# Attention on one core: value matmuls in pairs of key tiles, the denominators' reciprocal by way of DRAM, rings that run on over unit seams

### What is the reference?

```python
q = (x @ Wq.T).reshape(b, t, h_kv, g, d).transpose(0, 2, 3, 1, 4)   # g = 4 query heads for each kv head
k = (x @ Wk.T).reshape(b, t, h_kv, d).transpose(0, 2, 1, 3)
v = (x @ Wv.T).reshape(b, t, h_kv, d).transpose(0, 2, 1, 3)
att = jnp.einsum('bhgqd,bhkd->bhgqk', q, k) / scale                 # scale = sqrt(32)
att = jax.nn.softmax(att, axis=-1)
y = jnp.einsum('bhgqk,bhkd->bhgqd', att, v)
y = y.transpose(0, 3, 1, 2, 4).reshape(b, t, e)
return y @ Wo.T + bo
```

### What was edited?

The value matmuls of two key tiles are issued together in even tiles, behind the third transposed score tile, instead of four in each tile behind the second; the denominators move to even tiles (10, 12, 14, then 0, 2, 4 of the next unit). The four plain score matmuls of a tile alternate with the transposed ones. The transpose of the maxima stands directly ahead of the value block of tile 14. The rings of banks run on over unit seams, without the repeated bank at the end of a unit. The reciprocal of the denominators was eight 128x64 operations in PSUM on VectorE; now ScalarE copies the bank out, one row for each head goes through DRAM to 128x16, VectorE takes one reciprocal, and it goes back through DRAM and is broadcast; the product with y moves from VectorE to GpSimd. The last unit keeps the old way.

```diff
...
     NTURN = GH * (NB // P) * (T // NB)
-    NT1 = NTURN + 2
+    NT1 = NTURN + 1
     NSM = 3
     NST = 3
-    TQ = 4
+    TQ = 6
...
-    DEN_AHEAD = (13, 14, 15)
-    DEN_LATE = (0, 1, 2)
+    DEN_AHEAD = (10, 12, 14)
+    DEN_LATE = (0, 2, 4)
     RP = 8
-    RECIP_AT = 4
+    DEN_COPY = 4
+    RECIP_AT = 8
+    Y_AFTER = 3
+    DW = GH * NB // P
     TSTEP = 14
     PER = NTURN // KT
     LEAD = KT - TSTEP + 1
...
-        def bank(i):
-
-
-            return 1 if i == NX - 1 else i % NST
-
-        def since(i):
...
-            n = 1
-            while bank((i - n) % NX) != bank(i):
-                n += 1
-            return n
+        def order(u, c):
+
+            return 0 if is_first(u) else c % BODY or BODY
+
+        def bank(u, c, i):
+
+            return (order(u, c) + i) % NST
+
+        def since(c, i):
+
+            return 2 if c % BODY == 1 and i < 2 else NST
 
         def turns(k):
 
@@ -548,25 +558,33 @@
         def is_first(u):
             return isinstance(u, int) and u == 0
 
-        def place(q, first):
-
-            return q if first or q >= TQ else q - 2
+        def event(q):
+
+            return q if q < TQ else q + 1
 
         def nth_turn(u, q):
-            return u * NT1 + place(q, is_first(u))
-
...
+        def ring(u, c, e):
+
+            return (2 * order(u, c) - 2 * (order(u, c) > 0) - 2 * (order(u, c) > BODY // 2) + e) % NSM
+
+        def ring_wait(n, c, e):
+
+            return n + 1 + (1 if c % BODY in (1, BODY // 2 + 1) and e < 2 else 0)
...
+            def spread(v):
+                return v.rearrange("h (a w) -> (h a) w", w=DW)
+
+            def den_trip(u, c):
+
+                sp.wait_ge(den_copied, u + 2)
+                sp.dma_start(den_dram[0, c % 2], den_row[0:P:DH, :]
+                             ).then_inc(den_stored, 16)
+                sp.wait_ge(den_stored, 32 + u * 16)
+                sp.dma_start(den_in[:], spread(den_dram[0, c % 2])).then_inc(den_loaded, 16)
+                sp.wait_ge(rden_done, u + 1)
+                sp.dma_start(spread(den_dram[1, c % 2]), rden[:]).then_inc(rden_stored, 16)
+                sp.wait_ge(rden_stored, 32 + u * 16)
+                sp.wait_ge(y_done, 2 + u)
+                for h in range(GH):
+                    sp.dma_start(rden_b[h * DH:(h + 1) * DH, :],
+                                 den_dram[1, c % 2, h:h + 1, :].broadcast_to([DH, NB])).then_inc(rden_loaded, 16)
 
...
+                if not is_first(u):
+                    den_trip(u - 1, (c - 1) % BODY)
+                    store_y(u - 1, (c - 1) % BODY, g if c % QB else g - 1)
                 if not beyond(u, 1):
                     store_max(u + 1, c + 1)
-                if not is_first(u):
-                    store_y(u - 1, (c - 1) % BODY, g if c % QB else g - 1)
 
...
+            def y_out(u, c):
+
+                pool.wait_ge(rden_loaded, 16 * GH + u * 16 * GH)
+                pool.wait_ge(y_copied, u + 1)
+                pool.wait_ge(y_stored, 16 + u * 16)
+                nc.gpsimd.tensor_tensor(yo[c % 2][:], ysb[c % 2][:], rden_b[:], ALU.mult).then_inc(y_done, 1)
+
             def unit(u, c, g):
                 for j in range(PAIRS):
                     pair(u, j)
...
+            def copy_den(u):
+
+                act.wait_ge(den_done, 2 * ND + u * ND)
+                act.wait_ge(den_stored, 16 + u * 16)
+                nc.scalar.copy(den_row[:], dp[:]).then_inc(den_copied, 1)
 
             def unit(u, c, g):
                 for k in range(KT):
...
-                        nc.scalar.activation(pr[k % NP][:, h * NB:(h + 1) * NB], stp[bank(GH * k + h)][:],
+                        nc.scalar.activation(pr[k % NP][:, h * NB:(h + 1) * NB], stp[bank(u, c, GH * k + h)][:],
                                              ACT.Exp, scale=INV_SQRT_DH).then_inc(exp_done, 1)
-                        if k == 0 and h == 1 and not is_first(u):
+                        if k == 0 and h == GH - 2 and not is_first(u):
                             copy_y(u - 1, c - 1)
+                        if k == DEN_COPY and h == GH - 2 and not is_first(u):
+                            copy_den(u - 1)
 
...
+            def recip(u):
+                v.wait_ge(den_loaded, 16 + u * 16)
+                v.wait_ge(rden_stored, 16 + u * 16)
+                nc.vector.reciprocal(rden[:], den_in[:]).then_inc(rden_done, 1)
...
-                        if i == 1 and not is_first(u):
-                            if RECIP_AT <= k < RECIP_AT + RP:
-                                recip(u - 1, k - RECIP_AT)
-                            if k == RECIP_AT + RP:
-                                y_out(u - 1, c - 1)
+                        if i == 1 and k == RECIP_AT and not is_first(u):
+                            recip(u - 1)
...
 
                     if k == 0:
                         pe.wait_ge(m_stored, 32 + u * 32)
+                    transposing = k == TSTEP and not beyond(u, 1)
                     scores_t(u, c, k, 0)
-                    if k == TSTEP and not beyond(u, 1):
-                        transpose_max(u + 1, (c + 1) % BODY)
                     ahead_turn()
                     scores_t(u, c, k, 1)
-                    if k > 0:
-                        by_v(u, c, g, k - 1)
-                    elif not is_first(u):
-                        by_v(u - 1, (c - 1) % BODY, g, KT - 1)
-                    if k in DEN_AHEAD:
-                        denominators(u, DEN_AHEAD.index(k))
-                    if k in DEN_LATE and not is_first(u):
-                        denominators(u - 1, len(DEN_AHEAD) + DEN_LATE.index(k))
+                    ahead_turn()
                     scores_t(u, c, k, 2)
+                    if transposing:
+                        transpose_max(u + 1, (c + 1) % BODY)
+                    else:
+                        ahead_turn()
+                    if k % 2 == 0:
+                        for b in (2, 1):
+                            if k > 0:
+                                by_v(u, c, g, k - b)
+                            elif not is_first(u):
+                                by_v(u - 1, (c - 1) % BODY, g, KT - b)
+                        if k in DEN_AHEAD:
+                            denominators(u, DEN_AHEAD.index(k))
+                        if k in DEN_LATE and not is_first(u):
+                            denominators(u - 1, len(DEN_AHEAD) + DEN_LATE.index(k))
                     ahead_turn()
                     scores_t(u, c, k, 3)
-                    ahead_turn()
-                    ahead_turn()
+                    if transposing:
+                        ahead_turn()
 
...
```

More of the change, by code:

```diff
@@ L447, in _, with stage_attention @@
                     ins.then_inc(v_acc, 1)
-def stage_attention(nc, ctx, q_dram, k_dram, v_dram, y_dram, ident, wo_t, wo_raw, wo_loaded):
+def stage_attention(nc, ctx, q_dram, k_dram, v_dram, y_dram, den_dram, ident, wo_t, wo_raw, wo_loaded):
     NU = HKV * QB
@@ L499, in stage_attention @@
         yo = [sb(f"y_out{i}", [P, NB]) for i in range(2)]
+        den_row = sb("den_rows", [P, NB])
+        den_in = sb("den_spread", [P, DW])
+        rden = sb("rden_spread", [P, DW])
+        rden_b = sb("rden_rows", [P, NB])
         stp = [pb(f"scores_T{i}") for i in range(NST)]
@@ L511, in stage_attention @@
         const_done = sem("consts_done")
+        den_copied, den_stored, den_loaded = sem("den_copied"), sem("den_stored"), sem("den_loaded")
+        rden_stored, rden_loaded = sem("rden_stored"), sem("rden_loaded")
+        last_rden, last_y = sem("last_rden_done"), sem("last_y_done")
         rmax_done, rden_done = sem("row_max_done"), sem("rden_done")
@@ L549, in is_first, with turn_buffer, transpose_buffer, steps_done @@
             return isinstance(u, int) and u == 0
-        def place(q, first):
-            return q if first or q >= TQ else q - 2
+        def event(q):
+            return q if q < TQ else q + 1
         def nth_turn(u, q):
-            return u * NT1 + place(q, is_first(u))
-        def place_T(u):
-            return NTURN if beyond(u, 1) else NT1 + TQ - 2
+            return u * NT1 + event(q)
         def nth_transpose(u):
[L563 to L569, removed]
+            return (u + 1) * NT1 + (0 if beyond(u, 1) else TQ)
+        def ring(u, c, e):
+            return (2 * order(u, c) - 2 * (order(u, c) > 0) - 2 * (order(u, c) > BODY // 2) + e) % NSM
+        def ring_wait(n, c, e):
+            return n + 1 + (1 if c % BODY in (1, BODY // 2 + 1) and e < 2 else 0)
+        def turn_buffer(u, c, q):
+            return smp[ring(u, c, event(q))]
+        def transpose_buffer(u, c):
+            return smp[ring(u + 1, c + 1, 0 if beyond(u, 1) else TQ)][0:GH * NB // P, 0:P]
+        def steps_done(u, q):
+            return 2 if is_first(u) and q == TQ - 1 else 1
         def beyond(u, n):
@@ L594, in store_y @@
             def store_y(u, c, g):
-                sp.wait_ge(y_done, 2 + u + 1)
+                if not (isinstance(u, int) and u == NU - 1):
```

(73 more changed lines are left out.)

### Where does the old version spend its time?

How to read it: one execution, slowest core, us unless ns; L and a number is a source line. 1 busy time by engine, 2 the same in 40 slices (tenths; PEclk the granted TensorE clock), 3 DMA queues, 4 the chain that set the end, 5 groups by cost and what they waited for, 6 DMA issues and landing times. The chain is left out here.

```text
span 3790.4 us, 54755 instructions
## 1 busy us (share of the span) xinstructions
PE 3642.6 (96%) x17964; PEld 2304.7 (61%) x17964; DVE 2357.0 (62%) x3973; ACT 1655.3 (44%) x2959; POOL 1594.9 (42%) x573
## 2 busy tenths in 40 slices
PE   6998999999999999999999979989999999999999
PEld 4777444444444444444444428768888888887787
DVE  6442877877877877777778728844444444443637
ACT  3210366665666656666666653322222222213544
POOL 1111477877877878878878770000000000000010
PEclk8999799999999999999999999989999999999999
DMA  6663110101001010010100014541111111113222
GB/s 225 192 181 105 53 32 24 26 21 35 12 24 35 12 35 16 20 35 15 32 23 15 4 47 151 188 127 39 28 28 28 28 34 34 28 38 109 84 71 81
DMA packets 162569, 219.46 MB, mean 58 GB/s; under 512 B 28644, under 2 KB 109796, under 8 KB 158504
## 3 DMA queue, kind: packets, MB, share of 16 engines
q1 hardware_dynamic: 141368, 145.79, 13.6%
q0 software_dynamic: 18672, 68.70, 5.7%
q10 hardware_dynamic: 2304, 2.10, 0.2%
HBM read 153.75 MB, written 62.27 MB: 57 GB/s over the span
## 5 line engine op out<-in xcount | busy, mean ns | idle before, releaser
L689 DVE TENSOR_REDUCE att_chunk_max<-att_scores 128x1 f32<-128x512 f32 x2048 | 1284.7, 677 | 410.0 <-PE att_scores L760 402.6
L675 ACT ACTIVATE att_exp<-att_scores_T 128x512 f32<-128x512 f32 x2048 | 1122.5, 595 | 731.1 <-PE att_scores_T L774 717.8
L646 POOL TENSOR_TENSOR att_exp_pair<-att_exp 128x2048 f32<-128x2048 f32 x256 | 1169.8, 4580 | 438.5 <-ACT att_exp L675 438.5
L774 PE MATMUL att_scores_T<-att_q_stack,att_k_stack 98*128 98x512 f32 x2048 | 863.3, 425 | 10.4 <-ACT att_exp L675 6.6
L760 PE MATMUL att_scores<-att_k_stack,att_q_stack 96*128 96x512 f32 x2048 | 799.7, 437 | 40.7 <-DVE att_chunk_max L689 27.2
L774 PEld LDWEIGHTS att_scores_T<-att_q_stack,att_k_stack 98*128 98x128 f32 x2048 | 386.5, 189 | 495.3 <-ACT att_exp L675 285.1
L785 PE MATMUL att_y_acc<-att_exp,att_v_head 128*32 128x512 f32 x4096 | 548.0, 607 | 0.9 <-ACT att_exp L675 0.9
L760 PEld LDWEIGHTS att_scores<-att_k_stack,att_q_stack 96*128 96x128 f32 x2048 | 395.7, 193 | 244.6 <-DVE att_chunk_max L689 183.8
L1140 POOL DMA_DIRECT2D inter_scratch<-gu_inter x84 | 45.4, 540 | 884.2 <-DVE gu_inter L1083 884.2
L655 POOL TENSOR_TENSOR att_exp_pair<-att_exp_pair 128x2048 f32<-128x2048 f32 x64 | 293.9, 4593 | 5.0
L1194 ACT ACTIVATE gu_magnitude<-gu_value 128x512 f32<-128x512 f32 x88 | 55.7, 632 | 516.7 <-DVE gu_value L1225 516.7
(11 more groups left out here) (187 smaller groups left out, 4938.7 us busy)
## 6 DMA issues: line engine op xcount, KB each, us to landing
att_q_stack<-q_scratch SPq DMA_DIRECT2D x96, 256.0 KB, 4.8
shared_raw<-in_wd_t POOLq DMA_DIRECT2D x34, 256.0 KB, 3.0
qkv_x_tile<-in_x SPq DMA_DIRECT2D x16, 512.0 KB, 4.9
q_scratch<-qkv_qk_out_hi POOLq DMA_DIRECT2D x32, 256.0 KB, 3.1
q_scratch<-qkv_qk_out_lo POOLq DMA_DIRECT2D x32, 256.0 KB, 4.2
qkv_wqkv_raw<-in_wmod POOLq DMA_DIRECT2D x8, 1024.0 KB, 7.6
qkv_wmod<-in_wmod POOLq DMA_DIRECT2D x8, 1024.0 KB, 8.2
y_scratch<-att_y_out SPq DMA_DIRECT2D x32, 256.0 KB, 2.4
```

The lines of the kernel that those rows point to most:

```text
L646: nc.gpsimd.tensor_tensor(ps[PAIR_SLOT[j]][:], pr[2 * j % NP][:], pr[(2 * j + 1) % NP][:], ALU.add).then_inc(pair_done, 1)
L675: nc.scalar.activation(pr[k % NP][:, h * NB:(h + 1) * NB], stp[bank(GH * k + h)][:], ACT.Exp, scale=INV_SQRT_DH).then_inc(exp_done, 1)
L689: nc.vector.reduce_max(cmax[c % 2][:, q:q + 1], turn_buffer(u, q)[:], AX.X).then_inc(sm_done, 1)
L774: nc.tensor.matmul(stp[bank(i)][:], ks[c // QB % 2][0:SR + 2, k * P:(k + 1) * P], qs[c % 4][0:SR + 2, h, :], start=True, stop=True).then_i ...
```

### How fast was the old version?

| | |
|---|---|
| time, median of 3 | 3795.74 us (3791.44 to 3796.76) |
| the profiled execution: time / span | 3792.38 / 3790.4 us |
| TensorE matmul busy | 3642.6 us, 96% of the span |
| VectorE / ScalarE / GpSimd busy | 2357.0 / 1655.3 / 1594.9 us |
| from 1200 to 1800 us: TensorE / VectorE / ScalarE / GpSimd busy, granted clock | 587.52 / 461.36 / 367.49 / 475.64 us, 1.00 |
| row-max reductions (L689), 2048 | mean 677 ns |
| exponentials (L675), 2048 | mean 595 ns |
| landing of a store of row maxima (L603) | 1.8 to 1.9 us |

### What was expected?

The prediction took TensorE's program order as the bound in steady attention. It put the saving at 3.2 us a unit, times 32 about 100 us, less a little for longer ring waits: 3702 us, range 3660 to 3755 us.

### Faster or slower?

The edit saved 2.6% of the run time.

The changed kernel takes 3696.65 us (3694.71 to 3698.95, 4 runs) against 3793.59 us of the kernel before in the same session: ratio 0.9744, 95% interval 0.9730 to 0.9757, 97 us less. The span of the profiled execution is 3693.0 us.

What follows compares the result with a forecast made beforehand.

Steps and rivals of the forecast that it cites:

- Leaving and entering the 32-column block: TensorE's value blocks: entering and leaving costs about 0.3 us; pairing removes eight blocks a unit, 2.4 us.
- Ring waits of about 0.1 us a tile: Score matmuls outrun VectorE and ScalarE emptying three banks, so some 0.1 us a tile of waiting stays as before.
- the transpose's wait of 0.88 us: TensorE idles for VectorE after transposing the maxima; directly ahead of the value block this is covered, 0.9 us a unit.
- The change of the rings at the unit seams: At the seams between units, the change was expected to give perhaps 0.1 us a unit.
- The sum: The saving on TensorE was put together as 3.2 us a unit, times 32 units: about 100 us.
- The reciprocals lay in VectorE's slack: Reciprocals of the denominators on VectorE were covered by its slack, so changing them brings nothing by itself.
- The way to a slower kernel: GpSimd's product waits for the reciprocal, adds queue, TensorE stops: units of 59 us, about 3850 us; slower overall 0.08.
- slack of "several us": The round trips through DRAM were said to have several us to spare.

### Why the prediction hit the total and missed the shares

The main cause of the 97 us is the order of TensorE's work, and the largest single step, 51 us, was one that the prediction had no term for: the plain scores, whose maxima VectorE takes, now mostly alternate with the transposed ones, so that VectorE has emptied a bank of their ring of three when the next score needs it. The forecast of 3702 us came within 6 us of the measured 3697 us, but with its shares wrong; that they added up is luck. Starting from the kernel before and adding part after part:

| kernel | us | less than before, same session | step |
|---|---|---|---|
| before | 3793 | | |
| new normalisation alone | 3795 | -4 | +4 |
| and rings that run on | 3780 | 13 | -16 |
| and one plain score a tile moved, so that they alternate | 3729 | 63 | -51 |
| and value matmuls and transpose later, denominators in even tiles, no pairs | 3725 | 66 | -3 |
| and value matmuls in pairs: the changed kernel | 3697 | 97 | -31 |

The kernel before took 3793.6, 3791.4 and 3792.7 us in the three sessions, so steps of 3 or 4 us are barely clear of it. The step of 51 us lies within one session. These shares belong to this sequence. Pairs with the plain scores still bunched were not tried, so what pairing would give first is open; nor were alternating scores tried with the old normalisation and without pairs.

- **Leaving and entering the 32-column block costs 0.3 us; halving the blocks saves 2.4 us a unit.** The price was right. With alternating scores and no ring wait, a tile takes 3.06 us: eight score matmuls at 0.234 us are 1.87 us, the value matmuls 0.88 us (from the first of them to the denominators that follow directly), 0.31 us is left. The saving was not: undoing the pairs alone in the changed kernel cost 28.6 us, 0.9 us a unit (the traced execution of that kernel, 8 us faster than its median, has only 0.5 us in a plain unit). Pairing takes out 0.31 us in two tiles and puts ring waits back: sixteen score matmuls in a row, eight of them plain, start faster than VectorE empties three banks. Of the eight reductions between two blocks VectorE runs seven without a gap, 0.62 us each. There two plain scores with nothing between them take 0.56 us, not 0.47, the last plain score is followed after 0.43 us, not 0.32, and a few distances are 0.26 us. Two tiles take 6.06 us, where twice 3.06 less 0.31 would be 5.81 us; 0.25 us of the 0.31 is given back. Against the changed kernel without pairs, whose two tiles take 6.18 us, 0.12 us is left of it.
- **Ring waits of about 0.1 us a tile stay as before.** As a balance of before and after it held (0.10 us a tile before, 0.12 after), and that is why the total came out: 6.37 less 6.06 us is just one block. As an account of causes it failed: the new order removes the old waits (0.10 us x 16 tiles x 32 units = 51 us, the measured step of 51 us), and pairing makes new ones of nearly the same size. The prediction netted two changes to nothing and gave the whole sum to pairing.
- **The value block hides the transpose's wait of 0.88 us, worth 0.9 us a unit.** This is the step whose cause failed outright. The wait is gone, but moving the transpose back to its old place in the changed kernel cost 7.6 us in all, 0.2 us a unit. Before, the transpose counted as two events of the ring of three banks, so the plain score behind it waited for the reduction of the one directly ahead of it. With one event, and the old order, the wait fell from 0.88 to 0.32 us and the kernel by 15 to 16 us against the same one with the old rings (13 us against the kernel before). The change of the rings at the unit seams, which was put at 0.1 us, thus was 0.5 us a unit, but at the transpose: at the seam itself tiles took 4.02 to 4.05 us, like their neighbours, in the trace of before. Rings and place together, 0.5 and 0.2 us, come near the forecast of 0.9 and 0.1 us, though each was measured in another order.
- **The sum.** Its terms of 2.4, 0.9 and 0.1 us add up to 3.4 us a unit, not to the 3.2 us that the prediction went on with; that is 6 us of the time. The unit became 3.09 us shorter.
- **The reciprocals lay in VectorE's slack and bring nothing.** True by itself: the new normalisation in the old kernel left it at 3795 us, a ratio of 1.0011. It is not optional in the new order: with reciprocals and product back on VectorE the changed kernel took 3755.8 us, 59 us more. Two reductions and one reciprocal then come round every 1.60 us on VectorE, so a tile needs 3.20 us of it, and the tile is 3.03 us; tiles of this stretch took 3.38 us (6.76 us for two). The eight were put into four tiles there, since the denominators end in tile 4 and start again in tile 10. Part of the 59 us may be owed to that bunching; no run spreads them further.
- **The way to a slower kernel, GpSimd as the bound.** It did not come. GpSimd is busy 515 of 600 us, up from 476, its adds last 4580 ns as before, and it still waits 71.5 us for ScalarE. The slack of "several us" in the trips through DRAM was not there on the way back: in 30 of 31 units the product waits for its reciprocal, 1.2 us on average. It costs nothing seen, as GpSimd has idle time behind it.

On the price of a block the Trainium skill, "TensorEngine Tiling (Array Packing)", Key Properties, says: "Changing tiling mode (not just tile) drains the TensorE". The 0.3 us a visit agrees with a cost of each change of mode, and by that rule pairs should pay; they did, 28.6 us, less than the 77 us that eight visits of 0.3 us in 32 units make, because of the banks.

### What carries over to other kernels?

A ring of few banks limits an engine's program order by the distance between the users of one bank, not by mean load: spread the producers evenly before anything else, and let each event take one bank only. Lengthening the run between two costly blocks saves a block but strains every ring that the run feeds, so price both. And work that costs nothing in the slack of the old order can cost something in the new one (59 us here); when an order is tightened, the helper engines' peak load in a stretch counts, not their mean.

### What did the runs show of the hardware?

- A wait of 0.1 us on a busy TensorE leaves no idle time among its matmuls: from 1200 to 1800 us the kernel before is 587.52 us busy and the changed one, 5.4% faster by the unit, 595.50 us. Both look full. What hides in the first shows in two places: the distances between starts (0.34 us where 0.23 is the pitch), and the rows of the weight loads, where the load of the matmul that waits has 0.28 us of idle time ended by VectorE. Moving one plain score a tile took such idle time from 51.0 to 10.5 us in 600 us. It is no price: 0.28 us at a load went with 0.1 us lost, and the changed kernel has 64.1 us of it, part of it behind the value blocks (0.84 us at the first load behind one), where the block itself holds the load. The Trainium skill, "Perfetto Trace Analysis", Identifying the Most-Contended Engine, says that the busy share of matmuls is no good measure of how near a kernel is to its limit, as matmuls are pipelined; this trace agrees, with 97.9% and 99.3% for units of 57.4 and 54.3 us.
- A reciprocal on 128x64 in PSUM has a mean of 553 ns, and one on 128x16 takes 243 ns: spreading 4 x 512 denominators over all partitions cut eight instructions to one.
- The broadcast product takes 1284 ns on GpSimd (128x512, both inputs in SBUF), where VectorE took 677 ns with one of them in PSUM.
